# Bonus diagonal's products and their copy placed behind the second mix round for v, in front of the decay products

## What was changed

On TensorE the sixteen bonus products move from in front of mix round 0 for v to behind gate/up 16. They wait there for all eight `mix_half` operations of v, then `v_qk`. The wait for `v_dg` moves from mix round 0 to the decay product of head 3, the one that writes `PM[3]`; the decay products' own waits on `v_mx` are gone, since the wait ahead of the bonus products covers them. On VectorE `copy_diag` moves behind `make_h(it, 15)`, in front of `mix_sum(it, IV)`.

```diff
             qk_product(it)
             clear_pads(it)
-            copy_diag(it)
             mix_half(it, IV, 0)
             make_h(it, 14)
             mix_half(it, IV, 1)
             make_h(it, 15)
+            copy_diag(it)
             mix_sum(it, IV)
             make_h(it, 16)
             factors(it)
@@ tensor_program
             gate_up(it, 14)
             e.wait_ge(a_k, 4 * it + 4)
+            mix_round(it, IV, 0)
+            gate_up(it, 15)
+            mix_round(it, IV, 1)
+            gate_up(it, 16)
+            e.wait_ge(v_mx, 40 * it + 8 * MIX_POS[IV] + 8)
             e.wait_ge(v_qk, it + 1)
...
                 # 16 products PM[3][:, 4t+h] <- sb_x64, sb_u
             i.then_inc(t_dg, 1)
-            e.wait_ge(v_dg, it + 1)
-            mix_round(it, IV, 0)
-            gate_up(it, 15)
-            mix_round(it, IV, 1)
-            gate_up(it, 16)
             for h in range(NH):
-                e.wait_ge(v_mx, 40 * it + 8 * MIX_POS[IV] + 5 + h)
+                if h == 3:
+                    e.wait_ge(v_dg, it + 1)
                 i = e.matmul(PM[h][:], sb_ww2[:, 128 * h:128 * h + 128],
                              sb_h1[:], start=True, stop=True)
                 i.then_inc(t_w2, 1)
```

## The computation

```python
x5 = tanh((x + delta * x0_mu) @ x0_w.T).reshape(B, L, 5, LR)
mix = einsum('blnr,hnr->blnh', x5, x2_w.reshape(H, 5, LR)) + x_bias
r  = (x + delta * r_mu) @ r_w.T
wv = tanh((x + delta * w_mu) @ w_w1.T) @ w_w2.T + w_b2
k  = (x + delta * k_mu) @ k_w.T
v  = (x + delta * v_mu) @ v_w.T
...
w_ = -exp(w_)                                    # decay
...
diag = einsum('bhncd,hd,bhncd->bhnc', q, u, k)   # the bonus diagonal
o_intra = o_intra + diag[..., None] * v
```

## Baseline

| what | value |
|---|---|
| median of 3 runs | 1741.47 us (1739.62 to 1902.28) |
| the profiled execution: its own time, its span | 1747.32 us, 1745.7 us |
| spans of the eight cores | 1723.7 to 1745.7 us |
| TensorE matmul (PE) busy | 1673.4 us, 96% of the span |
| VectorE (DVE) busy | 1086.7 us, 62% |
| ScalarE (ACT) busy | 480.4 us, 28% |
| chain that ended last | PE 80%, DMA 10%, DVE 4%, issue 2% |
| mean granted TensorE clock, all cores | 0.990 to 0.997 |

### Its profile

One profiled execution on the slowest core, in us unless ns is written; L12 is line 12 of the kernel. 1 busy time (PEld: TensorE's weight loads), 2 busy tenths in 40 slices (PEclk: granted clock), 3 DMA queues, 4 the chain that ended last, 5 costly groups with the idle time before them and its releaser, 6 DMA issues.

```text
span 1745.7 us, 26548 instructions; the slowest of 8 cores (1723.7 to 1745.7 us)
## 1 busy us (share of the span) xinstructions
PE 1673.4 (96%) x9248; PEld 780.0 (45%) x9248; DVE 1086.7 (62%) x1844; ACT 480.4 (28%) x806; POOL 195.3 (11%) x408
## 2 busy tenths in 40 slices
PE   5899899999999999899999999999999999999998
PEld 2344344445444454343544445444454445544454
DVE  5475755657656577464775657757476485764756
ACT  1143211333114321142211432114321143212421
POOL 3111401112011020010200001000110001100000
PEclk9999899999999999999999999999999999999999
DMA  9999999997699877997436884465634355354412
GB/s 164 168 160 178 205 238 161 147 206 204 145 168 179 218 221 169 191 192 254 170 98 169 205 285 149 129 187 151 259 121 162 128 182 204 118 182 138 176 62 110
DMA packets 79234, 303.47 MB, mean 174 GB/s; under 512 B 10687, under 2 KB 15232, under 8 KB 73728
## 3 DMA queue, kind: packets, MB, share of 16 engines
q0 software_dynamic: 27456, 95.08, 34.5%
q10 hardware_dynamic: 25344, 124.79, 20.6%
q1 hardware_dynamic: 26304, 81.90, 13.6%
HBM read 348.56 MB, written 44.04 MB: 225 GB/s over the span
## 4 chain that ended last, share of the span: by engine, by line
PE 80%; DMA 10%; DVE 4%; issue 2%; ACT 1%; DVEq 1%; POOL 1%; SPq 1%; ACTq 0%; POOLq 0%
PE PB L1240 16%; PE PB L1245 15%; PE PB L1365 8%; PE PB L1354 7%; PE PB L1527 6%; PE PB L1504 6%; PE PB L1397 6%; PE PB L1466 3%; PE PB L1450 3%; DMA sb_wd<-kept_wd 3%; DMA sb_gu<-w_gu 3%; DMA sb_gu<-kept_gu 2%; DMA sb_wd<-w_fd 1%; PE PB L1273 1%; DVE sb_xin L920 1%
## 5 line engine op out<-in xcount | busy, mean ns | idle before, releaser
L1240 PE MATMUL PB<-sb_xnT,sb_gu 128*128 128x512 bf16 x1536 | 369.6, 384 | 25.8 <-DMA sb_gu<-w_gu 11.1
L1245 PE MATMUL PB<-sb_xnT,sb_gu 128*128 128x512 bf16 x1536 | 365.9, 381 | 0.0
L920 DVE SCALAR_TENSOR_TENSOR sb_xin<-PB,sb_xb,sb_dT 128x512 bf16<-128x512 f32 x320 | 218.0, 744 | 171.1 <-PE PB L1273 170.6
L691 ACT ACTIVATE sb_scr<-PB 128x512 bf16<-128x512 f32 x192 | 113.8, 597 | 560.1 <-PE PB L1245 540.2
L1240 PEld LDWEIGHTS PB<-sb_xnT,sb_gu 128*128 128x128 bf16 x1536 | 141.6, 98 | 214.6 <-issue 68.4
L1245 PEld LDWEIGHTS PB<-sb_xnT,sb_gu 128*128 128x128 bf16 x1536 | 151.4, 99 | 184.6 <-issue 6.1
L852 DVE SCALAR_TENSOR_TENSOR sb_hall<-PB,sb_scr 128x512 bf16<-128x512 f32 x192 | 130.6, 684 | 142.9 <-ACT sb_scr L691 142.7
L1365 PE MATMUL PB<-sb_wd,sb_hall 128*128 128x512 bf16 x768 | 179.8, 383 | 8.5 <-DMA sb_wd<-kept_wd 4.9
L1354 PE MATMUL PB<-sb_wd,sb_hall 128*128 128x512 bf16 x768 | 179.6, 383 | 6.9 <-DMA sb_wd<-w_fd 5.7
L459 POOL DMA_DIRECT2D sb_gu<-w_gu x106 | 57.5, 543 | 623.2 <-PE PB L1245 557.2
L700 ACT ACTIVATE sb_wc<-PB 128x512 bf16<-128x512 f32 x64 | 38.2, 597 | 316.2 <-PE PB L1365 316.2
(11 more groups left out here) (155 smaller groups left out, 1683.5 us busy)
## 6 DMA issues: line engine op xcount, KB each, us to landing
sb_gu<-w_gu POOLq DMA_DIRECT2D x106, 512.0 KB, 10.9
sb_gu<-kept_gu ACTq DMA_DIRECT2D x86, 512.0 KB, 4.9
sb_wd<-kept_wd ACTq DMA_DIRECT2D x56, 768.0 KB, 7.7
sb_ring<-kept_ring ACTq DMA_DIRECT2D x34, 1024.0 KB, 7.3
sb_xin<-x SPq DMA_DIRECT2D x48, 512.0 KB, 8.5
kept_gu<-sb_gu SPq DMA_DIRECT2D x24, 512.0 KB, 9.2
sb_ring<-w_g POOLq DMA_DIRECT2D x20, 512.0 KB, 13.0
sb_ring<-w_v POOLq DMA_DIRECT2D x16, 512.0 KB, 14.2
```

Source lines behind the costliest of these rows:

```text
L691: e.activation(out=sb_scr[:, p, :], in_=GB[p][:], func=AF.Silu, bias=0.0, scale=INV127).then_inc(a_silu, 1)
L920: e.scalar_tensor_tensor(out=sb_xin[:, p, c, :], in0=PM[j][:], scalar=sb_xb[:, n, c:c + 1], in1=sb_dT[:, c, :], op0=ALU.add, op1=ALU.mult) ...
L1240: e.matmul(GB[p][:], sb_gu[:, sl, 0, c, :], sb_xnT[:, c, :], start=(c == 0), stop=(c == NC - 1))
L1245: i = e.matmul(UB[p][:], sb_gu[:, sl, 1, c, :], sb_xnT[:, c, :], start=(c == 0), stop=(c == NC - 1))
```

## Timing with the edit

Run time stayed within half a per cent, down by 0.39%.

| what | before | with the change |
|---|---|---|
| median | 1742.43 us (8 runs) | 1736.38 us (8 runs) |
| ratio, 95% interval | | 0.9961 (0.9948 to 0.9974) |
| ratio when timed again, beside new runs of the kernel before | | 0.9971 (0.9960 to 0.9981) |
| the profiled execution: its time, its span | 1747.32, 1745.7 us | 1731.29, 1729.7 us |
| k projection to v projection, every pass | 27.31 us | 26.31 us |

The account below looks back on a forecast made before the run. TensorE was taken to bound the kernel where the change acts. Of 6.5 us freed, 1 to 1.5 us went to the seam and part to weight waits, leaving about 4 us: 1741.5 to 1737.5 us, range 1732 to 1742.5 us.

Parts of the forecast that it names:

- The size of the two waits: TensorE's waits for VectorE's q-k product, 2.1 us, and diagonal copy, 4.4 us, over eight passes: both go, 6.5 us freed.
- The cost of the new seam: Between gate/up 16 and the small products moved behind it: 1 to 1.5 us taken off the gain.
- The loss behind it: At the gate/up weight buffers: an earlier TensorE waits longer in early passes, taking part of the rest; about 4 us left.
- The new waits: All mix halves of v: no cost, ready 0.54 us early; copy's 0.55 us wait covered by three decay products, about 0.77 us.
- VectorE as the danger: Copy before the v mix sum holds VectorE some 0.7 us; if TensorE then waits every pass, about 1746 us.

## Review

### Why the prediction was right, and where its sum was off

**The cause.** The kernel is faster because TensorE no longer waits for VectorE twice per pass, once for the product of q and k in front of the bonus products and once for the copy of the diagonal behind them. From the k to the v projection a pass takes 26.31 us instead of 27.31 us. With the bonus products left in their old place but both waits taken out it takes 26.29 us; with the product's wait alone taken out 26.89 us, with the copy's alone 26.70 us. With the products moved as in the change, but the copy's wait put in front of all four decay products, it takes 26.87 us.

**The direction and the time: right.** Forecast were 1737.5 us and a gain of about 4 us; measured were 1736.38 us and 6.8 us (4.5 to 9.1), and 5.0 us (3.3 to 6.9) when the change was timed again. That the time is met to 1.1 us is in part luck: seven of the changed kernel's eight runs lie between 1731.19 and 1736.56 us, and three terms of the sum were off and partly cancelled. It had 6.5 us freed, 1 to 1.5 us lost at a seam and 1 to 1.5 us lost to weights; 8.0 us are freed, next to nothing is lost at the seam, and about 3 us do not arrive.

**The size of the two waits: too small.** The sum took the profile's rows, 2.1 and 4.4 us over eight passes, 6.5 us. With one wait at a time taken out, a pass gave up 0.41 and 0.61 us, 8.2 us in eight. The rows leave out what each wait lays bare of the matmul before it. A 512-column matmul takes 379 ns in the trace, but eight in a row take 1.73 us on the chain, 216 ns each: the last 163 ns of one run under the next. When the next has to wait, they lie bare, and the profile still counts them as busy. The profile models the ends of matmuls, so its 379 and 163 ns alone prove nothing; the shortened passes do. For the product's wait, 0.25 us idle and 0.16 us bare make the 0.41 us. For the copy's wait, 0.54 us idle and 0.07 us, by which mix round 0 starts ahead of the products' end where it need not wait (1594.78 against 1594.31 + 0.54 us), make 0.61 us, as measured. The Trainium skill, "TensorE: Matmul & The Clock Gate", section "Step-by-step: what each phase is for", says that the drain of one matmul overlaps the fill of the next; the trace agrees, by 379 ns for one matmul and 216 ns for each of eight in a row. Its section "Single matmul latency" gives (398 + N) / 2.4 ns for a matmul of N columns alone at the full clock, by which one column is estimated at 166 ns; the trace has 163 ns, a modelled end like the others.

**The cost of the new seam: next to none.** The forecast took off 1 to 1.5 us for the small products behind gate/up 16. With neither wait open a pass takes 26.31 us with the products there and 26.29 us with them in the old place, 0.02 us a pass. They take 0.38 us of the chain of waits there, against 0.55 us before: they start at 1601.52 us, under the last 0.16 us of gate/up 16, and not on an idle engine.

**The loss behind it: too small.** The forecast gave up some 1 to 1.5 us more, since a TensorE that comes earlier waits longer for weights. When the change was timed again, the mean of the eight cores fell by 5.0 us (4.0 to 5.9), from 1725.1 to 1720.1 us, so about 3 us of the 8.0 us freed do not arrive. With both waits taken out in the old place it is much the same, 4.7 us (3.4 to 6.1) of 8.2 us, so nothing points to the new place as the reason. The mechanism of the forecast is seen for a part of it only: in the fourth pass some cores wait for the weights of gate/up 18, 0.4 and 0.8 us as the mean of the eight cores in the two traces of the changed kernel. By subtraction the other 2 us or so lie outside the part from k to v projection, and what takes them stays open. Single executions are too coarse for it. From v projection to the next k projection the sum of seven gaps is 1300.7 us before, 1300.2 and 1297.6 us after, as the mean of the cores, but the execution profiled before was itself 4.9 us above its kernel's median (1747.32 against 1742.43 us).

**The new waits: rightly held to be free.** VectorE ended the mix halves of v 0.54 us before the bonus products asked for them. Its copy is covered by three of the decay products, which show no idle before them. **VectorE as the danger: rightly given a low chance.** The forecast feared that VectorE, held until the bonus products end, comes too late for TensorE (about 1746 us). It pushed the v mix sum 0.4 us back relative to the decay products, and 0.9 us of slack were left at gate/up 18.

### What to carry to other kernels

A short round trip between two engines (small product, small copy, next user of the same bank) costs more than its idle time in the profile: add the tail of the matmul before the wait, 0.16 us here. Such a trip belongs where the input is long ready and where a later user of the bank, not the next one, has to wait for the copy; here another bank in the old place did 0.61 of the 1.00 us without moving anything on TensorE. When the expected gain is below the scatter of whole runs, measure it on a stretch between two marks of the busy engine, and use whole-kernel times only to ask what part arrives; the mean of all cores scatters less there than the slowest core.

### What was not expected of the hardware

TensorE's clock fell in a stretch without any long pause. In the kernel before, with one round trip a pass (0.25 and 0.54 us idle around 0.54 us of one-column products), none of the 64 stretches shows a fall. With products, copy and wait done twice in a row (0.25, 0.43 and 0.54 us idle) the granted clock dropped to 1.2 GHz behind them in 41 of 64 passes, at about 1.7 us a time, which doubled the price of the second trip. What decides in which passes it falls was not tried.
